# A two-layer block with paged attention, an int8 product and routed adapters: stores, a weight step and adapter matmuls moved

## The chip, the cores and the metric

One core of a Trainium2 chip runs the whole kernel. The metric is the device time of one execution in microseconds; the kernel before takes 129.36 us (median of 3 runs, 129.12 to 129.60). PE is TensorE (matmul), DVE VectorE, ACT ScalarE, POOL GpSimd, SP the engine that only issues transfers here. "q" behind an engine's name means its queue of transfer issues.

## The reference, cut to what matters

The input x is 4 batches of 256 tokens of width 256, float32.

```
# layer 0: attention over a paged cache, then an int8 product
q, k, v = x Wq, x Wk, x Wv;  q, k = rope(rms(q)), rope(rms(k))    # 8 heads, 4 key groups, 32 wide
k_blocks, v_blocks = caches with the 256 new rows written at positions kv_len .. kv_len + 255
o = softmax(q k^T / 16, keys of the last 128 positions) v;  y = o Wo
w_scale = max|weight| / 127;  w_q = clip(round(weight / w_scale), -128, 127)
y_scale = max|y| / 127;       y_q = clip(round(y / y_scale), -128, 127)
x = x + (y_q w_q^T) * y_scale * w_scale + bias
# layer 1: an adapted weight, then a small mixture
h = x W^T + (x A[a]^T) Bm[a]^T * s[a]          # a: one of 8 adapters of rank 16 for each batch
x = x + relu(h Wup^T) Wdown^T + sum(softmax(top2(h Wgate^T))) * (h Wexpert)
```

## The kernel before, in words

All tensors stay in SBUF. The tokens are 8 tiles of 128 (two for each batch b; m or n numbers the tiles). The work has a front and a repeating part.

In the front PE computes keys and values of each batch (`keys_values`) and the queries (the loop behind it, into `q_bank`). ACT squares and copies them out (`kv_copies`, `q_copies`), DVE normalises and rotates the keys into `kv_new`, and SP stores them (keys and values of a tile together, lines 307 to 309) into `kv_rows` in device memory. The old cache rows that the window needs are gathered by two indirect loads of the pool (line 349), copied by ACT (`old_part`, line 548) and stored by SP (line 303). DVE works out for each window position which row of `kv_rows` it is (`idx`, lines 841 to 908). The pool waits for the index and for all stores and then gathers 12 tiles (4 batches, 3 chunks, line 394).

For layer 1 the kernel forms, for each batch, a composed weight `w_comp[b]` = (W + adapter) times (Wup | Wexpert | Wgate). `projected_weight` and `projected_adapters` (PE) form W times and Bm times those; `adapter(b)` multiplies the A rows of all 8 adapters, of which ACT has zeroed the ones not chosen (`selected_adapters`, line 561), with `b_proj`; ACT copies the result (`adapter_part`, line 603) and the pool adds the unadapted part (`adapted_weight`, line 390).

The repeating part, for each tile: PE `scores`; ACT and DVE `fold` the two halves of a window of 256 into 128 columns (lines 609, 958); DVE `maximum` (965); ACT `exps` (619); DVE `normalise` (971, 972); PE `turn_probs`; ACT copies (627); the pool masks the older half (`older`, 429); PE `attend` and `output`; DVE `quantise`; PE `turn_rounded` and `int_product`; DVE `residual` (996, 1000); PE `turn_x1`, `expert`, `up`, `shared`; DVE `gate_in`, `gated`, `finished`; SP stores the output. `int_weight` makes the rounded weight once: DVE scales and rounds it by adding a large constant (938) and clamps it (940), PE turns it, ACT copies it.

The order of the work on each engine is written out by hand as a list of calls at the end of each engine's block (from lines 433, 666, 1027 and 1344). Every engine runs its own list strictly in order and waits on semaphores; eight PSUM banks (bA, bB, bT0, bT1 and the four of `ps_scores`) are handed round by that order.

## Time and profile before

| | us |
|---|---|
| median of 3 runs | 129.36 |
| the profiled execution | 129.06 |
| its span, first to last instruction | 127.3 |
| busy PE / DVE / ACT / POOL | 106.6 / 102.4 / 85.5 / 64.3 |

Busy time is the sum over an engine's instructions. A row of a timeline gives the start, the busy time of the instructions merged into it, engine, line, operation, what it writes and reads and how many; brackets say how long the engine stood idle before it and what ended that. Matmuls are recorded in several passes for one float32 product.

### The profile page before, as it was taken

Reading aid. Unit: us, or ns where it says so; the run is one execution under the profiler, and the core shown is the slowest. Engines: PE = TensorE matmul, PEld = TensorE weight load, DVE = VectorE, ACT = ScalarE, POOL = GpSimd, SP = SyncE. Lnnn points to the kernel's source line nnn. Section 1 sums busy time; section 2 is a strip of 40 time slices with the busy share of each in tenths; the row PEclk is TensorE's granted clock in tenths of the full one; section 3 lists DMA queues with packets and bytes.
Section 4 is the critical chain, followed back from the end, with each engine's and each line's share of the span. In section 5 each row is a group of like instructions: output and inputs, shape, how many; then the busy total and the mean of one; then the engine's idle time right before and its main releaser. Section 6 shows DMA issues by size and latency. Waiting matters only on the chain.

```text
span 127.3 us, 2323 instructions
## 1 busy us (share of the span) xinstructions
PE 106.6 (84%) x735; PEld 74.7 (59%) x735; DVE 102.4 (80%) x230; ACT 85.5 (67%) x271; POOL 64.3 (50%) x69
## 2 busy tenths in 40 slices
PE   6989999992969943159895985999998999999990
PEld 2378988461435431057554464776677687688880
DVE  0896699999967999995979999898969878647652
ACT  2747619996155999808998994979897594434330
POOL 8795970000577899805891799930620360550000
PEclk9999999999689999855999999999999999999999
DMA  3999997554042301000210000000000200200022
GB/s 98 299 364 253 184 295 255 136 199 184 1 117 88 115 9 31 10 5 0 68 58 0 0 5 0 3 0 5 0 0 3 88 0 0 82 0 8 0 82 82
DMA packets 6412, 9.95 MB, mean 78 GB/s; under 512 B 752, under 2 KB 5140, under 8 KB 6292
## 3 DMA queue, kind: packets, MB, share of 16 engines
q1 hardware_dynamic: 5008, 6.99, 17.6%
q0 software_dynamic: 704, 2.16, 6.4%
q10 hardware_dynamic: 688, 0.66, 1.6%
q8 instruction: 6, 0.10, 0.3%
q14 instruction: 6, 0.05, 0.1%
HBM read 7.12 MB, written 2.69 MB: 77 GB/s over the span
## 4 chain that ended last, share of the span: by engine, by line
PE 44%; DVE 29%; DMA 12%; ACT 8%; issue 3%; POOL 1%; SPq 1%; DVEq 0%; POOLq 0%
PE ps_spare L1111 15%; PE ps_turn L1111 12%; PE ps_scores L1111 9%; PE ps_turn L1114 7%; DMA kv_rows<-kv_new 5%; DVE probs L972 5%; DMA xT<-in_x_turned 4%; ACT probs L619 4%; DVE w_i L938 3%; DMA kv<-kv_rows,idx 2%; DVE folded L958 2%; DVE neg_max L965 2%; DVE xT L1000 1%; ACT folded L609 1%; PE ps_spare L1114 1%
## 5 line engine op out<-in xcount | busy, mean ns | idle before, releaser
L619 ACT ACTIVATE probs<-folded,neg_max 128x128 f32<-128x128 f32 x64 | 24.8, 394 | 0.0
L429 POOL TENSOR_SCALAR_AFFINE_SELECT turned<-turned 128x1024 f32<-128x1024 f32 x8 | 8.7, 1094 | 27.7 <-ACT turned L627 27.7
L394 POOL DMA_INDIRECT kv<-kv_rows,idx x12 | 12.1, 1007 | 17.6 <-DMA kv_rows<-kv_new 14.7
L1114 PE MATMUL ps_turn<-cst,probs 128*128 128x128 f32 x64 | 9.6, 299 | 4.6 <-DVE probs L972 4.6
L627 ACT COPY turned<-ps_turn 128x1024 f32<-128x1024 f32 x8 | 8.1, 1012 | 7.6 <-PE ps_turn L1114 7.4
L958 DVE COPY_PREDICATED folded<-cst,ps_scores 128x512 f32<-128x512 uint32 x16 | 11.0, 727 | 2.6 <-ACT folded L609 2.5
L972 DVE TENSOR_TENSOR probs<-probs,rden 128x1024 f32<-128x1024 f32 x8 | 12.5, 1557 | 0.3
L619 ACT ACTIVATION_READ_ACCUMULATOR probs<-folded,neg_max 128x1 f32 x64 | 12.3, 193 | 0.0
L1114 PEld LDWEIGHTS ps_turn<-cst,probs 128*128 128x128 f32 x64 | 7.9, 155 | 7.3 <-issue 6.1
L1111 PE MATMUL ps_scores<-w_qkv,xT 128*128 128x256 f32 x48 | 11.0, 382 | 0.4 <-DMA xT<-in_x_turned 0.4
L1111 PEld LDWEIGHTS ps_scores<-w_qkv,xT 128*128 128x128 f32 x48 | 9.0, 190 | 2.0 <-issue 0.9
L965 DVE TENSOR_REDUCE neg_max<-folded 128x8 f32<-128x1024 f32 x8 | 9.7, 1209 | 0.1
L609 ACT COPY folded<-ps_scores 128x512 f32<-128x512 f32 x16 | 8.9, 586 | 1.2 <-PE ps_scores L1111 1.1
L390 POOL TENSOR_TENSOR w_comp<-w_comp,w_proj 128x1024 f32<-128x1024 f32 x4 | 9.6, 2403 | 0.0
L1111 PE MATMUL ps_scores<-kT,qT 32*128 32x256 f32 x128 | 9.2, 406 | 0.0
L1111 PEld LDWEIGHTS ps_spare<-k_raw,w_comp 128*128 128x128 f32 x56 | 7.2, 191 | 0.7 <-issue 0.4
L1111 PE MATMUL ps_spare<-k_raw,w_comp 128*128 128x128 f32 x56 | 7.5, 277 | 0.0
L1111 PEld LDWEIGHTS ps_scores<-kT,qT 32*128 32x128 f32 x128 | 6.8, 201 | 0.6
L1111 PE MATMUL ps_spare<-ones 128*128 128x512 bf16 x15 | 5.5, 548 | 1.0 <-POOL ones L332 1.0
L1111 PE MATMUL ps_spare<-w_comp,k_raw 128*128 128x264 f32 x20 | 5.4, 392 | 0.2 <-ACT yT L641 0.2
L1111 PE MATMUL ps_spare<-w_rest,kv_new 128*128 128x256 f32 x16 | 4.2, 386 | 1.4 <-DVE xT L1000 1.4
L1111 PE MATMUL ps_scores<-b_proj,a_sel 128*128 128x512 f32 x8 | 5.2, 786 | 0.0
(237 smaller groups left out, 272.4 us busy)
## 6 DMA issues: line engine op xcount, KB each, us to landing
xT<-in_x_turned SPq DMA_DIRECT2D x4, 256.0 KB, 5.6
x_tok<-in_x SPq DMA_DIRECT2D x1, 1024.0 KB, 5.5
kv_rows<-kv_new SPq DMA_DIRECT2D x2, 512.0 KB, 6.3
w_rest<-in_w_rest SPq DMA_DIRECT2D x1, 904.0 KB, 11.9
out_x<-xT SPq DMA_DIRECT2D x3, 256.0 KB, 2.1
kv_rows<-turned SPq DMA_DIRECT2D x1, 576.0 KB
w_qkv<-in_w_qkv ACTq DMA_DIRECT2D x2, 256.0 KB, 4.2
w_rest<-in_w_rest SPq DMA_DIRECT2D x1, 512.0 KB, 12.0
```

Of the source, the lines that this page charges most:

```text
L390: pool.tensor_tensor(w_comp[:, b, :, 0:X_GATE], w_comp[:, b, :, 0:X_GATE], w_proj[:, :, 0:X_GATE], ALU.add).then_inc(pool_eff, 1)
L394: pool.indirect_dma_start(out=kv[:, b, c, :], out_offset=None, in_=kv_rows[:, :], in_offset=bass.IndirectOffsetOnAxis(ap=idx[:, c, b:b + 1 ...
L429: pool.affine_select(pT_old[:, m % 2, :, :], pT_all[:, m % 2, :, :], pattern=[[0, H], [-1, P]], compare_op=ALU.is_gt, fill=0.0, base=0, ch ...
L609: nc.scalar.copy(folded[:, n % 2, 4 * k:4 * k + 4, :], ps_scores[:, 2 * k:2 * k + 2, :].rearrange("p g (i k) -> p (g i) k", i=GS)[:, :, P: ...
L619: nc.scalar.activation(probs[:, n % 2, h, :], folded[:, n % 2, h, :], ACT.Exp, bias=neg_max[:, n % 2, h:h + 1], accum_out=den[:, n % 2, h: ...
L627: nc.scalar.copy(pT_all[:, m % 2, :, :].rearrange("p h t -> p (h t)"), ps_turn[:, :, :].rearrange("p k t -> p (k t)")).then_inc(act_pT, 1)
L938: last = dve.tensor_scalar(w_i[:, c, :], w_i[:, c, :], w_inv[:, c:c + 1], MAGIC, ALU.mult, ALU.add)
L958: dve.copy_predicated(folded[:, n % 2, 4 * k:4 * k + 4, :], cst[:, C_OLD:C_OLD + P].bitcast(U32).unsqueeze(1).to_broadcast([P, H // 2, P]) ...
L965: dve.tensor_reduce(neg_max[:, n % 2, :], folded[:, n % 2, :, :], AX.X, ALU.max, negate=True).then_inc(dve_max, 1)
L972: dve.tensor_tensor(probs[:, q, :, :], probs[:, q, :, :], rden[:, q, :].unsqueeze(2).to_broadcast([P, H, P]), ALU.mult).then_inc(dve_probs, 1)
L1111: return nc.tensor.matmul(out_, lhsT, rhs, start=start, stop=stop)
L1114: return nc.tensor.transpose(out_, in_, ident)
```

## The change

1. Stores. The values of all tiles are stored as soon as ACT has copied them, the keys in two stores of their own when DVE has them; the store of the old rows is issued by ACT right after its two copies, and these two copies come before ACT's first square root. The second part of `w_rest`, the bias row and `x_tok` are loaded after the first batch is gathered. PE forms the row tables before the third batch's keys and values; one multiply of the masks `m_ge`, `m_le` comes ahead of the keys on DVE.
2. Weight. DVE's `int_weight` stands ahead of `query_step(1)` and the first fold, and its clamp is left out.
3. Adapters. Each batch's chosen adapter rows (A, Bm and the scale) are gathered by one indirect load into 32 partitions for each batch (`ab_sel`, 16 of them live). PE turns the Bm part, and `adapters(d, pairs)` does the four batches as matmuls on 32 partitions, each into its own bank, once for each half d. ACT's four scaled copies go; its four copies of `w_comp` cover two batches and one half each.
4. The written order of all five engines is another, and banks are handed round otherwise. `POOL_NORM` is empty, so `normalise` stays on DVE.

```diff
-            sp.dma_start(lora_sb[:, :], lora).then_inc(lora_in, 16)
...
-            sp.dma_start(bias_bc[:, :], dram_view(bias_in, [[0, P], [1, D]])).then_inc(row_in, 16)
-
-            sp.dma_start(w_rest[:, :, W_O:], rest[:, :, W_O:]).then_inc(wrest_in[1], 16)
-            sp.wait_ge(old_in, 32)
-            sp.dma_start(x_tok[:, :, :], x.rearrange("b (u p) d -> p (b u) d", p=P)).then_inc(x_in, 16)
-
-            sp.wait_ge(act_old, 2)
-            sp.dma_start(kv_rows[NEW:, :].rearrange("(s o) c -> s o c", o=BLOCK), old_rows).then_inc(old_out, 16)
+            rows = kv_rows[0:NEW, :].rearrange("(p n) c -> p n c", n=NT)
             sp.wait_ge(act_kv, 2 * B)
-            rows = kv_rows[0:NEW, :].rearrange("(p n) c -> p n c", n=NT)
+            sp.dma_start(rows[:, :, P:], kv_new[:, :, P:]).then_inc(new_out, 16)
             for k in range(2):
                 sp.wait_ge(dve_k, k + 1)
                 tiles = slice(NT // 2 * k, NT // 2 * (k + 1))
-                sp.dma_start(rows[:, tiles, :], kv_new[:, tiles, :]).then_inc(new_out, 16)
+                sp.dma_start(rows[:, tiles, 0:P], kv_new[:, tiles, 0:P]).then_inc(new_out, 16)
+
+            sp.wait_ge(kv_end[0], 16)
+            sp.dma_start(w_rest[:, :, W_O:], rest[:, :, W_O:]).then_inc(wrest_in[1], 16)
+            sp.dma_start(bias_bc[:, :], dram_view(bias_in, [[0, P], [1, D]])).then_inc(row_in, 16)
+            sp.dma_start(x_tok[:, :, :], x.rearrange("b (u p) d -> p (b u) d", p=P)).then_inc(x_in, 16)
...
+            pool.wait_ge(dve_adapt, 1)
+            pool.indirect_dma_start(out=ab_sel[:, :], out_offset=None, in_=lora,
+                                    in_offset=bass.IndirectOffsetOnAxis(ap=ab_i[:, 0:1], axis=0)).then_inc(lora_in, 16)
...
+            pool.wait_ge(lora_in, 16)
+            link(pool.tensor_tensor(live[:, :], ab_sel[:, L_S:L_S + 1], cst[:, C_LIVE:C_LIVE + 1], ALU.mult))
+            pool.tensor_tensor(sel[:, :], cst[:, C_BMASK:C_BMASK + B], live[:, :].to_broadcast([P, B]),
+                               ALU.mult).then_inc(pool_sel, 1)
 
             pool.wait_ge(dve_idx, 1)
-            pool.wait_ge(new_out, 16 * 2)
+            pool.wait_ge(new_out, 16 * 3)
             pool.wait_ge(old_out, 16)
...
             gather(1, 2)
+            value_step(0)
             gather(2, 0)
             gather(2, 1)
+            gather(2, 2)
+            gather(3, 0)
             rotate_scale_q(2)
-            gather(2, 2)
-            value_step(0)
+            rotate_scale_q(3)
+            older(0)
+            gather(3, 1)
+            value_step(1)
             adapted_weight(0)
-            value_step(1)
-            older(0)
-            gather(3, 0)
-            value_step(2)
-            gather(3, 1)
+            older(1)
             gather(3, 2)
-            older(1)
...
+            old_part(0, old_k)
+            old_part(1, old_v)
+            act.wait_ge(act_old, 2)
+            act.dma_start(kv_rows[NEW:, :].rearrange("(s o) c -> s o c", o=BLOCK), old_rows).then_inc(old_out, 16)
             act.wait_ge(dve_var, 1)
             nc.scalar.activation(std[:, 0:NT * G], var[:, 0:NT * G], ACT.Sqrt).then_inc(act_std, 1)
-            act.wait_ge(old_in, 32)
-            old_part(0, old_k)
-            old_part(1, old_v)
+            act.wait_ge(pe_bT, 1)
+            nc.scalar.copy(b_turned[:, :, :].rearrange("p c k -> p (c k)"), ps_turn[:, 0, 0:D]).then_inc(act_bT, 1)
             q_copies(0)
...
-                nc.scalar.copy(b_proj[:, :], bS2)
+                act.wait_ge(pool_sel, 1)
+                nc.scalar.mul(b_proj[:, :], bS2, live[:, 0:1])
...
             q_copies(1)
-            selected_adapters()
             q_copies(2)
+            root_q0()
             projected_weight()
-            root_q0()
             projected_adapters()
             q_copies(3)
-            adapted_gates()
-            adapter_part(0, score_pair[1])
+            adapter_part(0, 0, [turn_pair, spare_pair])
+            adapter_part(0, 1, [turn_pair, spare_pair])
+            adapter_part(1, 0, score_pair)
             root_q()
-            queries(0, bA)
-            first_keys(bB)
-            last_keys(bB)
-            adapter_part(1, turn_pair)
+            first_keys(bA)
+            queries(0, bT1)
+            adapter_part(1, 1, score_pair)
+            nc.scalar.activation(exp_ahead[:, :], cst[:, 0:1], ACT.Exp)
             fold(0, 0)
             fold(0, 1)
-            nc.scalar.activation(exp_ahead[:, :], cst[:, 0:1], ACT.Exp)
-            adapter_part(2, spare_pair)
-            keys(1, bT0)
+            last_keys(bT0)
+            queries(1, bB)
+            adapted_gates()
+            keys(1, bT1)
+            exps(0, 0, H // 2)
             fold(1, 0)
             fold(1, 1)
-            queries(1, bB)
-            exps(0, 0, H // 2)
+            int_weight()
             exps(0, H // 2, H)
...
-                link(last)
-                dve.tensor_scalar(w_i[:, :, :], w_i[:, :, :], MAGIC + QMAX, MAGIC - QMAX - 1,
-                                  ALU.min, ALU.max).then_inc(dve_wround, 1)
+                last.then_inc(dve_wround, 1)
...
+            outside_sequence(0)
             variance_rest()
-            outside_sequence(0)
+            int_weight()
             query_step(1)
             fold(0, 0)
             fold(0, 1)
+            maximum(0)
             outside_sequence(1)
-            maximum(0)
             fold(1, 0)
             fold(1, 1)
             maximum(1)
-            int_weight()
             normalise(0)
...
+            pe.wait_ge(lora_in, 16)
+            pe.wait_ge(dve_rid, 1)
+            for c in range(DC):
+                last = turn(ps_turn[:, 0, c * P:(c + 1) * P], ab_sel[:, L_B + c * P:L_B + (c + 1) * P])
+            last.then_inc(pe_bT, 1)
             pe.wait_ge(wq_in, 16)
...
-            def adapter(b, pair):
-
-                pe.wait_ge(act_sel, b + 1)
+            def adapters(d, pairs):
+
                 pe.wait_ge(act_ww, 2)
-                for d in range(DC):
-                    last = mm(pair[:, d, :], a_sel[:, b, d * P:(d + 1) * P], b_proj[:, :], stop=(b in POOL_ADDS))
-                    if b not in POOL_ADDS:
-                        last = mm(pair[:, d, :], ident, w_proj[:, d, 0:X_GATE], start=False)
+                for b in range(B):
+                    rows = slice(b * RB, (b + 1) * RB)
+                    last = mm(pairs[b // 2][:, b % 2, :], ab_sel[rows, L_A + d * P:L_A + (d + 1) * P], b_proj[rows, :])
                 last.then_inc(pe_eff, 1)
```

The rest of the diff is the order of calls after the first tile on DVE, ACT, PE and the pool, with other banks.

## Rows read from the trace of the kernel before

**Rows 1.** The page: busy time, share of span, instructions; granted clock in 40 slices.
```profile
PE 106.6 (84%) x735; PEld 74.7 (59%) x735; DVE 102.4 (80%) x230; ACT 85.5 (67%) x271; POOL 64.3 (50%) x69
PEclk9999999999689999855999999999999999999999
```
**Rows 2.** Busy time by stage: stretch, length, engines, granted clock, DMA share, GB/s.
```profile
49.00:53.10 4.10, 0.84 (x6) 0.39 (x4) 4.03 (x4) 4.01 (x19) 4.09 (x4) 1.00 0.11 32
55.40:60.00 4.60, 4.60 (x31) 3.37 (x32) 3.53 (x5) 2.23 (x4) 1.38 (x2) 0.50 0.02 4
...
55.25:125.10 69.85, 64.19 (x519) 47.23 (x519) 56.49 (x132) 48.23 (x169) 30.90 (x23) 0.97 0.06 20
```
**Rows 3.** The chain that ended last: start, us, what.
```profile
25.26 6.99 DMA kv_rows<-kv_new
...
33.03 1.27 POOL kv L394
...
34.61 2.78 DMA kv<-kv_rows,idx
...
54.02 1.24 DVE probs L972
```
**Rows 4.** Timeline of ACT and SP's queue around the stores.
```profile
16.05 0.39 ACT L506 COPY kv_new<-ps_scores 128x256 f32<-128x256 f32 x1
19.42 1.88 ACT L548 COPY turned<-folded 36x2048 f32<-36x2048 f32 x1
23.13 0.33 SPq L303 DMA_DIRECT2D kv_rows<-turned  x1
```
**Rows 5.** Timeline of PE: adapter matmuls, and matmuls on 32 and 128 rows.
```profile
32.17 3.29 PE L1111 MATMUL ps_scores<-b_proj,a_sel 128*128 128x512 f32 x4
...
39.93 1.03 PE L1111 MATMUL ps_scores<-kT,qT 32*128 32x256 f32 x16
...
70.48 1.88 PE L1111 MATMUL ps_scores<-b_proj,a_sel 128*128 128x512 f32 x4
```
**Rows 6.** Issues of transfers: what, issuer, count, median us to landing.
```profile
out_x<-xT SPq DMA_DIRECT2D x3, 256.0 KB, 2.1
...
folded<-in_k_blocks,idx_h POOLq DMA_INDIRECT x1, 9.5
probs<-in_v_blocks,idx_h POOLq DMA_INDIRECT x1, 10.2
```
**Rows 7.** Timeline of PE in the front.
```profile
15.32 3.62 PE L1111 MATMUL ps_spare<-w_qkv,xT 128*128 128x256 f32 x16
...
25.66 3.12 PE L1111 MATMUL ps_scores<-w_rest 128*128 128x512 f32 x16
```
**Rows 8.** Timeline of ACT from the adapter projection to the first exponentials.
```profile
29.87 0.57 ACT L587 COPY b_proj<-ps_scores 128x512 f32<-128x512 f32 x1
...
35.50 1.01 ACT L603 COPY w_comp<-ps_scores 128x1024 f32<-128x1024 f32 x1 [2.84 <-PE ps_scores L1111]
...
41.04 1.07 ACT L609 COPY folded<-ps_scores 128x512 f32<-128x512 f32 x2
...
46.29 0.42 ACT L619 ACTIVATE probs<-folded,neg_max 128x128 f32<-128x128 f32 x1
```
**Rows 9.** The tile w_i: durations (min/median/max ns), first and last start.
```profile
L938 DVE TENSOR_SCALAR w_i<-w_i,w_inv x2: 873/1992/3111, 49.1 to 49.9; 128x256 f32<-128x256 f32 x2
...
L940 DVE TENSOR_SCALAR w_i<-w_i x1: 828/828/828, 53.0 to 53.0; 128x512 f32<-128x512 f32 x1
```
**Rows 10.** Timeline of DVE: the variance of the other queries.
```profile
33.26 1.75 DVE L854 TENSOR_REDUCE var<-q_sq 128x48 f32<-128x1536 f32 x1
```
**Rows 11.** Timeline of POOL: a query rotation's first and last step, and the first masking.
```profile
43.39 1.49 POOL L407 TENSOR_TENSOR rot_b<-q_raw,sin_q 128x256 f32<-128x256 f32 x2
...
47.56 1.05 POOL L414 TENSOR_TENSOR q_sq<-rot_a,rstd 128x512 f32<-128x512 f32 x1
...
58.45 1.09 POOL L429 TENSOR_SCALAR_AFFINE_SELECT turned<-turned 128x1024 f32<-128x1024 f32 x1 [4.87 <-ACT turned L627]
```

More of the change, by code:

```diff
@@ L422, in value_step, with normalise @@
                                    ALU.subtract).then_inc(pool_vd, 1)
+            def normalise(m):
+                q = m % 2
+                pool.wait_ge(dve_rden, POOL_NORM.index(m) + 1)
+                pool.tensor_tensor(probs[:, q, :, :], probs[:, q, :, :],
+                                   rden[:, q, :].unsqueeze(2).to_broadcast([P, H, P]), ALU.mult).then_inc(pool_probs, 1)
             def older(m):
@@ L1255, in turn_probs @@
             def turn_probs(m):
-                pe.wait_ge(dve_probs, m + 1)
+                if m in POOL_NORM:
+                    pe.wait_ge(pool_probs, POOL_NORM.index(m) + 1)
+                else:
+                    pe.wait_ge(dve_probs, m + 1 - sum(k < m for k in POOL_NORM))
                 for h in range(H):
@@ L1377, in _ @@
             pe.wait_ge(act_pT, 1)
+            attend(0, bT1)
+            pe.wait_ge(act_oT, 1)
             turn_probs(1)
+            output(0, bB)
+            scores(4)
+            pe.wait_ge(act_pT, 2)
+            queries(3, bT0)
             pe.wait_ge(act_qT, 3)
-            attend(0, bA)
-            pe.wait_ge(act_pT, 2)
-            output(0, bT1)
-            pe.wait_ge(act_kT, 4)
-            pe.wait_ge(act_oT, 1)
-            int_weight()
-            scores(4)
-            turn_rounded(0, bT0)
@@ L1404, in _ @@
-            int_product(1, bA)
-            pe.wait_ge(dve_yround, 2)
-            turn_x1(0, bB)
+            attend(1, bA)
+            pe.wait_ge(dve_yround, 1)
+            turn_rounded(0, bB)
+            pe.wait_ge(act_qT, 4)
+            turn_probs(2)
+            pe.wait_ge(act_oT, 2)
+            output(1, bA)
+            scores(5)
+            pe.wait_ge(act_pT, 3)
+            int_product(0, bT1)
+            pe.wait_ge(dve_yround, 2)
+            attend(2, bA)
+            pe.wait_ge(dve_x1, 1)
@@ L1407, in _ @@
+            turn_rounded(1, bT1)
+            turn_x1(0, bT0)
+            pe.wait_ge(act_yT, 1)
+            keys(3, bB)
             pe.wait_ge(act_oT, 3)
+            expert(0, bA)
+            pe.wait_ge(act_x1T, 1)
             pe.wait_ge(act_yT, 2)
             turn_probs(3)
+            pe.wait_ge(act_kT, 5)
+            output(2, bB)
+            scores(6)
+            pe.wait_ge(act_pT, 4)
+            up(0, bT0)
+            pe.wait_ge(dve_yround, 3)
+            turn_rounded(2, bB)
+            attend(3, bT1)
@@ new lines, in _ @@
+            output(5, bA)
+            pe.wait_ge(act_oT, 7)
+            turn_probs(7)
+            pe.wait_ge(dve_yround, 6)
+            output(6, bA)
+            pe.wait_ge(act_pT, 8)
+            turn_rounded(5, bT1)
+            pe.wait_ge(act_yT, 6)
+            attend(7, bT1)
+            pe.wait_ge(dve_moe, 5)
+            int_product(5, bB)
+            pe.wait_ge(dve_yround, 7)
+            turn_rounded(6, bA)
+            pe.wait_ge(act_oT, 8)
+            output(7, bT1)
+            shared(4, bT0)
```

485 lines of the change are left out of this document (224 added, 261 removed).

## The prediction

> **What bounds the kernel now.** I read, in this order, the page's busy line and clock line, busy time by stage, the chain that ended last, and then the timeline of each engine around the two places where the chain loses most. The page shows PE, DVE and ACT all busy for two thirds of the span or more, PE most, and a TensorE clock at full speed except around slices 10 and 16 to 18 [rows 1]. So no engine is the bound all the way. The stages show two halves [rows 2]. From 33 to 60 us PE works little or at the low clock: 0.84 us of work in 49.00 to 53.10, and a granted clock of 0.50 in 55.40 to 60.00, the lower of its two levels (1.2 GHz), after the idle time before it. In 55.25 to 125.10 PE is busy 64.19 of 69.85 us, DVE only 56.49, ACT 48.23: there PE is nearly the bound, with 5.7 us of gaps. The chain goes through the key store (6.99 us), the gather (1.27 issue, 2.78 landing), the first scores, and then through DVE's quantisation of the feed-forward weight [rows 9] into the first normalised probabilities at 54.02 [rows 3]. The question is what each part takes off the front, up to 55.25, and off the PE-bound rest.
>
> **Values ahead of keys, old rows on ACT's queue, other loads later.** Now the pool's gathers wait for two stores of 512 KB (keys and values) and one of 576 KB, all issued from 23 us on, 1.6 MB by 32.26. The values are in kv_new at 16.05 + 0.39 = 16.44 [rows 4], so their 512 KB can leave 8 us earlier; the old rows leave at about 21 instead of 23.13, since ACT copies them (1.88 each) before its std step. What is left behind the last key is 2 x 256 KB. The keys themselves come slightly earlier: PE turns the row tables before the third batch, which gives DVE its input 1.4 us sooner (12.25 less one batch of 1.7), but one DVE multiply (0.57) moves ahead of the keys, one 0.14 instruction is added and eight pool table operations now run beside more of DVE's instructions and delay them; together I put the last key at 24.8 against 25.26 [rows 3], bounds 24.4 and 25.8. The nearest rows for 256 KB are a landing of 2.1 us (an output store [rows 6]) and, from the other side, the present 6.99 [rows 3]: I take 3.6, giving 28.4. DVE's index is ready at 28.90 now and 27.9 then. The first gather starts near 29.0 instead of 33.03, 4 us earlier. But that lead is worth little by itself: keys of batch 0 would be there at 33.4, and what feeds the scores from the other side is not (below). I count it at zero; if the gather is as late as now, PE's first_keys waits at 37.5, within 0.5 us of where it would run anyway.
> The Trainium skill, "DMA: Bandwidth & Descriptors", section on queues, rings and completion order, says that a semaphore's write lands only after every earlier write of that DMA engine, across its queues. That speaks against the split: the small key stores would still be held by the old rows. By it the gather would begin between 29 and 33; as above the sum would not change by more than 0.5. No row before shows the two apart.
> x_tok, the bias and the second part of w_rest (1.66 MB) now leave after batch 0 is gathered, some 35.5, and at the 225 GB/s of the stores (1.6 MB in 7 us) land by 43. Their readers are the pool's bias step and output(0), at 55 or later: nothing. Gathers of batch 1 and 2 may be 1 to 2 us slower beside them, covered since batch 1 is needed at about 43 and its last gather is issued by 36.4.
>
> **The adapter front.** Now the adapter rows come by a plain load and ACT scales four copies (4 x 0.50); adapter(b) costs PE 3.29 us once at the low clock and 1.88 to 1.98 three times, the last in the PE-bound half at 70.48 [rows 5]. After, all four are eight matmuls on 32-partition row groups, each to its own bank. The trace has such a packing: the scores' 8 products on 32 rows x 256 columns (16 records) take 1.03, where 2 products on 128 rows x 512 columns (4 records) take 1.88, so one of 256 columns 0.47 [rows 5]: four row groups take little more time than one product. Four at 512 columns should then take 1.0, both halves 2.0; without any overlap 2 x 3.8, still less than the 9.0 of now. PE saves 1.4 to 7 in all, but in the front PE is not the bound; what counts is the 1.88 in the PE-bound half.
> The price: a third indirect load on the pool, issued at about 7.6, and PE now waits for it before the query projections. The two indirect loads beside it land 9.5 and 10.2 us after issue [rows 6]; with less queued ahead I take 9.4, landing at 17.0 (bounds 15.5 and 19). PE then turns two tiles (0.5) and starts the projections at 17.5 instead of 15.32, and the two projections behind them follow without a gap, so projected_adapters ends at 31.0 instead of 28.78 [rows 7]. ACT is behind them: b_proj at 31.1 instead of 29.87. From there ACT's own work to the first fold is: b_proj, b_gate, w_proj, q copies 2.6; w_comp three times 1.01, with adapters(0) of PE mostly behind the q copies; std, kT, qT 1.2; w_comp 1.0; the Exp table and its activation 1.5: together 9.3 plus 0.4 of waits, so fold(0) at 40.8 against 41.04 now [rows 8]. Now three waits stand in that stretch (2.84, 0.85, 1.46); they go, and the late front and table load, now behind the fold, use them up. Zero gain here, with 1.5 either way for the landing.
>
> **The weight quantised ahead of the first fold.** This is the largest term. Now DVE reaches int_weight at 48.0 and leaves at 53.87: 5.8 us, of which one of two equal 128x256 instructions takes 3.11 and the other 0.87, and the clamp 0.83 [rows 9]. The long one runs beside the pool's 2.33 us w_comp addition. After, the clamp is gone, and it sits at about 35.7 beside gathers; penalties of half that width take 0.33 to 0.46 there, so I take 0.4 each and 2.0 in all (bounds 1.4 and 5). The Trainium skill's "GPSIMD Engine Reference", section Specifications, says that GpSimd's SBUF interfaces are shared with VectorE for a DVE instruction in a 2-port mode or with two SBUF inputs; the trace agrees (3.11 against 0.87).
> DVE: variance_rest [rows 10] must wait for q_copies(3), 33.8 instead of 33.26; 1.8, then 2.0, then query_step 4.0: 41.6, where fold(0) starts now at 41.66. So the step is hidden in DVE's slack. Then outside_sequence(1) (1.3) is behind the maximum: neg_max ends at 44.1 instead of 45.4; ACT has queries(1), gates and keys(1) done by 44.1. Exponentials begin at 44.2 instead of 46.29 [rows 8]. Then 3.1 for the eight, 1.07 for fold(1), 0.94 for int_weight's two copies between them: 49.4, and probs(0) is written from 49.6 instead of 54.02. The front gains 4.4. What is late next is ACT, not DVE. PE's int_weight moves into PE's idle time (1.2 us less in the PE-bound half), which I leave out of the sum.
>
> **Pool order and the rest.** Both query rotations come before older(0). The first rotation takes 5.2 (43.39 to 48.61), the other, beside more of DVE's work, 6.3: from 42.2 the pool ends them at 53.2 to 54.7, and older(0) starts there instead of at 58.45 [rows 11]. PE needs it about 53.5, so it costs 0 to 1. ACT's and PE's order by row sums gives probs(1) at 55.6 instead of 56.6, probs(2) at 62 instead of 65.6, probs(3) at 68.7 instead of 73.6: the lead dips and comes back. The changed order of all engines has no price of its own that I can sum; its bound is PE's 5.7 us of gaps growing or shrinking. Value: zero, bounds -2 and +4.
>
> **Sum.** Profiled execution 129.06 (span 127.3, 1.76 around it). Minus 4.4 (front), minus 1.9 (adapter(3) out of the PE-bound half): 122.8. The profiled run is 0.3 below the median of 129.36, so 123.1.
>
> **Rivals.**
> A, the lead is partly given back: probs(1) leads by only 1 us, and PE gaps grow by 3 in an order where each queue waits for others. Then 126. For it: the 1 us; against: the bound engine after 55 us is PE and its work shrinks.
> B, the stores do not end earlier: the small key stores are held until the old rows have landed, and the gather starts at 33 as now. That is what the rule of "DMA: Bandwidth & Descriptors" in the Trainium skill would do. For it: all the 1.6 MB end together now. Against: the values leave 8 us earlier. 0.5 lost: 123.6.
> C, slower: the indirect adapter load holds PE's in-order queue ahead of the query projections. Everything to fold(0) moves one for one with its landing after 17.0, and the 6.3 us are gone at a landing of 23.3. At 25 the time is 131. For it: indirect loads took 10.2 us; against: that was with 1 MB more queued.
> D, more than summed: int_weight (1.2) off the PE-bound half, an earlier landing (1.5) and no low clock after 50 us (4.60 busy us at clock 0.50, half of it lost): up to 5 more, 119 to 121.
>
> **Chances.** Forecast with B, 121.5 to 125: 0.46. D: 0.17. A: 0.21. No change (A with a dip twice as long): 0.06. C and other slower: 0.10. About 0.5% is what a measurement of this kernel can tell from no change. The likeliest case's own range is 121.5 to 125; for 8 in 10 the range goes to D and A: 119.5 to 127.6. Faster by over 0.5%: 0.84; within: 0.06; slower: 0.10.
>
> **What would show it.** Right: the first kv gather before 30.5; PE's projections starting at 16 to 18.5; fold(0) on ACT at 40 to 42; the two w_i instructions under 1 us each, before fold(0); probs(0) written from 48.5 to 50.5; adapters(0) and (1) under 1.2 us each at the full clock; PE busy above 0.9 after 55. Wrong: a PE wait on ab_sel beyond 20; pool's older on the chain; w_i at 3 us again under a gather; probs(0) after 52.

## The result, and the profile after

Forecast were 123.1 us (119.5 to 127.6) and faster. Measured: 132.59 us median of 4 runs (132.02 to 133.76), against 129.24 for the kernel before, run beside it on the same chip: ratio 1.027, 95% interval 1.019 to 1.034. The changed kernel is slower by 3.3 us; whether by more than 2% the interval leaves open. Its profiled execution took 133.76 us, with a span of 132.0. (Here and below, medians are over all runs and ratios over the undisturbed ones alone, so that the two can differ, most in e6, by 1.6%.)

The page of the changed kernel (busy time; granted clock in 40 slices; two groups with busy time and mean ns of one) answers to [rows 1]:

```profile
PE 107.8 (82%) x737; PEld 76.4 (58%) x737; DVE 103.6 (78%) x229; ACT 84.9 (64%) x268; POOL 71.1 (54%) x72
PEclk9999999998599559959995899968999999999998
L991 DVE TENSOR_TENSOR probs<-probs,rden 128x1024 f32<-128x1024 f32 x8 | 15.1, 1890 | 0.3
L403 POOL TENSOR_TENSOR w_comp<-w_comp,w_proj 128x1024 f32<-128x1024 f32 x4 | 11.6, 2889 | 0.0
```

The same two groups in the kernel before, which were not among the rows ahead of the prediction:

```profile
L972 DVE TENSOR_TENSOR probs<-probs,rden 128x1024 f32<-128x1024 f32 x8 | 12.5, 1557 | 0.3
L390 POOL TENSOR_TENSOR w_comp<-w_comp,w_proj 128x1024 f32<-128x1024 f32 x4 | 9.6, 2403 | 0.0
```

Eight equal DVE instructions take 2.6 us more, four equal ones of the pool 2.0 more. Nothing in them was changed. PE has hardly more work than before (107.8 against 106.6, part of it at the low clock) and 4.7 us more span.

**Where the lead goes.** The start of the normalised probabilities, probs(m), read from DVE's timeline, marks each tile. All experiments but e11 are in the table, so that it need not be given again. Each row is one execution; that of e2 took 127.91 us, of e3 130.25, of e7 124.20 and of e9 132.03, 1 to 3 us off the medians given below:

| kernel | probs(0) | (1) | (2) | (3) | (5) | (7) | last DVE |
|---|---|---|---|---|---|---|---|
| before | 54.02 | 56.61 | 65.60 | 73.61 | 88.39 | 105.46 | 124.71 |
| after | 51.79 | 57.46 | 64.79 | 75.06 | 93.64 | 110.23 | 129.37 |
| e1 loads back | 49.20 | 55.51 | 63.52 | 73.58 | 91.61 | 107.64 | 126.74 |
| e2 loads behind batch 1 | 50.48 | 58.23 | 63.99 | 70.37 | 88.39 | 104.42 | 123.53 |
| e3 old order, late loads | 50.89 | 57.99 | 67.73 | 74.68 | 89.55 | 106.61 | 125.87 |
| e4 weight alone | 50.24 | 55.77 | 64.19 | 72.38 | 87.16 | 104.22 | 123.47 |
| e5 new front, old order | 50.22 | 58.52 | 68.24 | 74.95 | 89.81 | 106.86 | 126.12 |
| e6 stores alone | 54.24 | 56.84 | 65.31 | 73.64 | 88.42 | 105.48 | 124.73 |
| e7 changed, small additions | 49.55 | 55.89 | 63.20 | 69.58 | 84.67 | 100.69 | 119.79 |
| e8 before, small additions | 53.05 | 55.65 | 64.68 | 70.97 | 85.85 | 102.91 | 122.16 |
| e9 changed, additions placed | 50.53 | 57.48 | 66.09 | 72.73 | 87.82 | 103.84 | 127.65 |
| e10 weight, additions placed | 50.11 | 54.95 | 63.50 | 69.94 | 85.57 | 102.80 | 122.06 |
| e12 changed, placed again | 49.24 | 55.97 | 64.58 | 71.14 | 86.23 | 102.33 | 121.44 |
| e13 the same, late loads | 51.03 | 57.43 | 66.05 | 72.54 | 87.63 | 103.66 | 122.79 |
| e14 before, additions placed | 51.78 | 54.38 | 62.83 | 69.26 | 84.90 | 102.12 | 121.38 |

After leads by 2.2 us at probs(0), half of the 4.4 forecast; one tile later it is 0.85 behind, and at the end 4.7. So there are two questions: what eats the front, and what eats the rest.

**The front.** The timelines of SP's queue, PE and ACT in the changed kernel (start us, us, then what was waited for):

```profile
35.29 0.37 SPq L311 DMA_DIRECT2D w_rest<-in_w_rest  x1
35.70 0.47 SPq L312 DMA_DIRECT2D bias_bc<-in_bias_in  x1
36.21 0.43 SPq L313 DMA_DIRECT2D x_tok<-in_x  x1
...
43.20 0.87 PE L1133 MATMUL ps_turn<-cst,kv 128*128 128x128 f32 x3 [3.53 <-DMA kv<-kv_rows,idx]
...
44.97 0.59 ACT L540 COPY qT<-ps_spare 128x512 f32<-128x512 f32 x1 [4.22 <-PE ps_spare L1133]
45.98 0.43 ACT L638 ACTIVATE probs<-folded,neg_max 128x128 f32<-128x128 f32 x1
```

And the last gather of batch 1 in its chain of waits (start us, us):

```profile
35.98 7.09 DMA kv<-kv_rows,idx
```

Three plain loads leave as soon as batch 0 is gathered. The gather issued among them lands after 7.09 us instead of 2.78 [rows 3]; PE stands 3.53 us for its keys, and ACT, whose query copy is queued ahead of the exponentials, 4.22. The first exponential runs at 45.98 instead of the forecast 44.2 (46.29 before [rows 8]), though its maximum was there at 42.17 + 1.22 = 43.4.

**The rest.** DVE and the pool of the changed kernel side by side, twice (start us, us):

```profile
64.79 3.92 DVE L991 TENSOR_TENSOR probs<-probs,rden 128x1024 f32<-128x1024 f32 x1
65.25 2.36 POOL L383 TENSOR_TENSOR x_tok<-x_tok,bias_bc 128x1024 f32<-128x1024 f32 x1
68.85 1.06 PE L1133 MATMUL ps_turn<-cst,probs 128*128 128x128 f32 x8 [3.17 <-DVE probs L991]
...
81.48 2.49 DVE L991 TENSOR_TENSOR probs<-probs,rden 128x1024 f32<-128x1024 f32 x1
80.53 2.37 POOL L383 TENSOR_TENSOR x_tok<-x_tok,bias_bc 128x1024 f32<-128x1024 f32 x1
82.84 3.35 POOL L403 TENSOR_TENSOR w_comp<-w_comp,w_proj 128x1024 f32<-128x1024 f32 x1
84.40 2.07 DVE L1019 TENSOR_TENSOR xT<-kv_new,x_tok 128x256 f32<-128x256 f32 x1
```

Alone, the DVE product takes 1.23 us (so five of the eight in the kernel before, one of them in [rows 3]). Beside the pool's bias addition it takes 3.92, and PE waits 3.17 for it. It ends 1.10 us after the pool's addition does (68.71 and 67.61): that fits a DVE that stands still until the pool is through and only then does its work. The second pair shows the other direction too: the pool's second addition starts while DVE's product is running, and takes 3.35 instead of 2.36.

### The profile page after: what moved, and what is told of

Read it like the earlier page. It is cut to its first block, busy times and chain, and to the rows that moved or that the text cites. A ratio compares the mean times of both kernels' runs of the same rounds, so it can differ in the third digit from the quotient of the medians.

```text
span 132.0 us, 2324 instructions
## 1 busy us (share of the span) xinstructions
PE 107.8 (82%) x737; PEld 76.4 (58%) x737; DVE 103.6 (78%) x229; ACT 84.9 (64%) x268; POOL 71.1 (54%) x72
## 4 chain that ended last, share of the span: by engine, by line
PE 42%; DVE 22%; POOL 10%; ACT 10%; DMA 9%; issue 6%; POOLq 0%; DVEq 0%
PE ps_spare L1130 15%; PE ps_turn L1130 12%; DVE probs L991 6%; PE ps_scores L1130 6%; PE ps_turn L1133 6%; DMA kv<-kv_rows,idx 5%; ACT probs L638 3%; POOL kv L407 3%; DMA kv_rows<-kv_new 3%; PE ps_spare L1133 3%; POOL ang L363 2%; DVE xT L1019 2%; ACT turned L646 1%; POOL penalty L339 1%; DVE kv_new L1004 1%
## 5 line engine op out<-in xcount | busy, mean ns | idle before, releaser
L991 DVE TENSOR_TENSOR probs<-probs,rden 128x1024 f32<-128x1024 f32 x8 | 15.1, 1890 | 0.3
L1133 PE MATMUL ps_turn<-cst,probs 128*128 128x128 f32 x64 | 8.5, 275 | 7.1 <-DVE probs L991 6.0
L403 POOL TENSOR_TENSOR w_comp<-w_comp,w_proj 128x1024 f32<-128x1024 f32 x4 | 11.6, 2889 | 0.0
L1130 PE MATMUL ps_scores<-kT,qT 32*128 32x256 f32 x128 | 10.8, 464 | 0.0
L1130 PE MATMUL ps_spare<-w_rest,kv_new 128*128 128x256 f32 x24 | 7.7, 454 | 1.9 <-DVE xT L1019 1.3
L1130 PEld LDWEIGHTS ps_scores<-kT,qT 32*128 32x128 f32 x128 | 7.9, 235 | 0.9
L1130 PE MATMUL ps_spare<-w_comp,k_raw 128*128 128x264 f32 x24 | 6.5, 393 | 0.2 <-issue 0.2
L1130 PEld LDWEIGHTS ps_spare<-w_rest,kv_new 128*128 128x128 f32 x24 | 4.7, 212 | 2.9 <-DVE xT L1019 1.6
L1130 PE MATMUL ps_turn<-w_rest,rot_a 128*128 128x256 f32 x20 | 6.1, 434 | 0.1
L1019 DVE TENSOR_TENSOR xT<-kv_new,x_tok 128x256 f32<-128x256 f32 x8 | 5.4, 678 | 0.3
```

What stands on the lines that cost most here:

```text
L403: pool.tensor_tensor(w_comp[:, b, :, 0:X_GATE], w_comp[:, b, :, 0:X_GATE], w_proj[:, :, 0:X_GATE], ALU.add).then_inc(pool_eff, 1)
L991: dve.tensor_tensor(probs[:, q, :, :], probs[:, q, :, :], rden[:, q, :].unsqueeze(2).to_broadcast([P, H, P]), ALU.mult).then_inc(dve_probs, 1)
L1019: dve.tensor_tensor(x1[:, m % 4, :], z_tok[:, q, :], x_bias[:, m, :], ALU.add).then_inc(dve_x1, 1)
L1130: return nc.tensor.matmul(out_, lhsT, rhs, start=start, stop=stop)
L1133: return nc.tensor.transpose(out_, in_, ident)
```

## The experiments

Theory L: the late loads hold the gather of batch 1. Theory C: the pool's six big additions (four of w_comp, two of the bias; 2.36 us each) now meet DVE's products of two SBUF tensors. Theory O: the new order is slower of itself. Theory P: PE is not the bound, so that less PE work gives nothing.

**e1 and e2, the loads.** e1 puts them back; e2 leaves them late, but behind batch 1.

e1 (the three loads that stood behind batch 0 go with the wait):

```diff
+            sp.dma_start(bias_bc[:, :], dram_view(bias_in, [[0, P], [1, D]])).then_inc(row_in, 16)
+            sp.dma_start(w_rest[:, :, W_O:], rest[:, :, W_O:]).then_inc(wrest_in[1], 16)
+            sp.wait_ge(old_in[0], 16)
+            sp.wait_ge(old_in[1], 16)
+            sp.dma_start(x_tok[:, :, :], x.rearrange("b (u p) d -> p (b u) d", p=P)).then_inc(x_in, 16)
...
-            sp.wait_ge(kv_end[0], 16)
```

e2:

```diff
-            sp.wait_ge(kv_end[0], 16)
+            sp.wait_ge(kv_end[1], 16)
```

> The changed kernel with its three late loads (second part of w_rest, bias, x_tok) put back where they stood, the first two behind the integer weight's load and x_tok behind the two old-row gathers. Loads theory (they hold the last gather of batch 1 for 7.09 us, and PE then waits 3.53 and ACT 4.22): the gather lands within 3.5 us of its issue, probs(0) is written from 49 instead of 51.79, and the time falls by 2 to 4 us from 132.6 to about 129.5. Order theory (the loss lies in the order written for the repeating part, 78.0 us from probs(0) to the end against 71.1 before): probs(0) comes earlier but the end moves by under 1 us. The price of this edit: x_tok lands beside the stores, so the first gather may start 1 to 2 us later.

> The changed kernel with the three loads issued when batch 1 is gathered instead of batch 0. Loads theory: as for the loads put back, without the cost on the stores: last gather of batch 1 lands within 3.5 us, the time falls by 2 to 4 us to about 129.5; the loads now slow the gathers of batch 2, which PE needs only at 48.9. Order theory: under 1 us.

e1: 131.9 us, ratio 1.022 (1.011 to 1.033); its profiled span is 129.4 against 132.0, and probs(0) stands at 49.20, the forecast place. So L is right for the front, 2.6 us of span in these two executions. By the medians only 0.7 us are gained, less than the 2 to 4 expected; e13 below measures the price again. And from probs(0) to the last DVE instruction it takes 77.5 us, as after (77.6), where before takes 70.7: the larger part of the loss is elsewhere. e2: 130.89 (127.91 to 132.81), too wide a spread for a verdict; its trace shows the delay handed on: a gather of batch 2 landed after 8.8 us, and PE waited 1.72 for it. The same trace holds the plainest sight of theory C:

```profile
63.99 1.30 DVE L991 TENSOR_TENSOR probs<-probs,rden 128x1024 f32<-128x1024 f32 x1
65.01 2.52 POOL L383 TENSOR_TENSOR x_tok<-x_tok,bias_bc 128x1024 f32<-128x1024 f32 x1
```

The lists of the pool and of DVE are those of the changed kernel, but here the bias addition happened to start 1.02 us behind the product and not 0.46, and the product took 1.30 instead of 3.92. From probs(2) to probs(3) this execution needs 6.4 us, the changed kernel's 10.3; the collision at probs(4) is still there (2.50).

**e3 and e5, the old order behind the new front.** From the first normalised tile on, all four engines work in the order of before, in e3 with late loads, in e5 with the loads back.

```diff
             fold(3, 1)
-            attended(0, bT1)
-            exps(2, 0, H // 2)
             turned_probs(1)
+            attended(0, bA)
+            exps(2, 0, H // 2)
             exps(2, H // 2, H)
...
```

> The changed front with the order of before for everything from the first normalised tile on (ACT, DVE, PE, and the pool's whole list from the first gather), without adapter(3) and int_weight in it, the three loads as in the changed kernel. Order theory: the stretch from probs(0) to the end falls from 78.0 to about 70 (71.1 of before less the 1.9 of adapter(3)), and the time to 123 to 126. Loads theory: the late gather stays, and with it most of the loss: 129 to 132.

> The changed front (values first, adapter rows packed, weight ahead of the first fold) with w_rest's second part, the bias and x_tok loaded where they were before, and from the first normalised tile on the order of before on every engine. Theory 'late loads and order': the two costs add up, so both go: probs(0) at 49 to 50 as with the loads back alone, 75 us from there to the last DVE operation as with the old order alone, hence an end at 124.5 and a time of 125 to 127. Rival 'the gain is eaten anyway' (whatever leads at probs(0) is lost by the second tile, since PE or POOL holds it): the time is not under the 128.6 of the old order with late loads.

e3: 128.63, ratio 0.991 (0.986 to 0.997), in neither of the two ranges expected (123 to 126, 129 to 132). e5: 130.01, ratio 1.003 (0.999 to 1.008). My forecast for e5, that both gains add up to 125 to 127, missed; the rival's outcome, not under 128.6, came. Its timeline says why:

```profile
46.80 0.98 POOL L408 DMA_INDIRECT kv<-kv_rows,idx  x1 [0.15 <-issue]
...
50.00 0.87 PE L1134 MATMUL ps_turn<-cst,kv 128*128 128x128 f32 x3 [2.49 <-DMA kv<-kv_rows,idx]
51.21 1.92 PE L1131 MATMUL ps_scores<-kT,qT 32*128 32x256 f32 x16
...
58.52 1.67 DVE L992 TENSOR_TENSOR probs<-probs,rden 128x1024 f32<-128x1024 f32 x1
```

The pool's old order has a query rotation ahead of the last gather of batch 2, PE's new front has the keys of batch 2 ahead of the scores of tile 2, and ACT has the fold of these ahead of the exponentials of tile 1. Each half fits its own partner. So the two runs are no clean test of O; e5 shows only that a lead at probs(0) can be gone by probs(1) (58.52, where before has 56.61).

**e4, the weight step alone.** The kernel before, with the weight quantised on DVE ahead of the second query step, without the clamp.

```diff
+            outside_sequence(0)
             variance_rest()
-            outside_sequence(0)
+            int_weight()
             query_step(1)
...
```

> The kernel before with the weight step alone: DVE's int_weight ahead of query_step(1), its clamp left out, outside_sequence(0) and (1) moved as in the change. My prediction's largest term said that this takes 4.4 us from the front: without the late adapter front exps(0) would start at 44.5 to 46, probs(0) be written from 49.5 to 50 instead of 54.02, and the time be 125 to 127. Rival: the lead is lost again on ACT's order (exps(1), turned_probs), since PE's gaps are filled from other engines: 128 to 129.5.

e4: 127.62, ratio 0.988 (0.984 to 0.991): 1.6 us, not 4.4, and between the two ranges expected. Both quantising instructions take 0.61 us together, as hoped, and probs(0) starts at 50.24. But:

```profile
50.24 4.16 DVE L970 TENSOR_TENSOR probs<-probs,rden 128x1024 f32<-128x1024 f32 x1
...
50.95 2.35 POOL L390 TENSOR_TENSOR w_comp<-w_comp,w_proj 128x1024 f32<-128x1024 f32 x1
```

The pool's addition that had lengthened the weight step to 3.11 us [rows 9] is still there. It now lengthens what DVE does instead, probs(0), by 2.9.

**e6, the stores alone.** Values ahead of keys, old rows from ACT's queue, on the kernel before.

```diff
+            sp.dma_start(rows[:, :, P:], kv_new[:, :, P:]).then_inc(new_out, 16)
...
+            act.dma_start(kv_rows[NEW:, :].rearrange("(s o) c -> s o c", o=BLOCK), old_rows).then_inc(old_out, 16)
```

> The kernel before, with the one change that the values are stored ahead of the keys, the old rows are copied ahead of the first root and stored from ACT's queue. First gather at 29 to 30 instead of 33.03. Theory of the prediction (this lead is worth nothing by itself, since DVE's weight step stands before probs(0)): probs(0) at 53.5 to 54, time within 0.5 of before. Rival: the chain of waits went through the store and the gather, so the time falls by 1.5 or more.

e6: 129.08 against 129.28, 5 runs from 125.99 to 130.24, ratio 0.982 (0.974 to 0.990) from the two shortest (125.99 and 127.44); that is too little for a verdict, and neither the prediction's zero nor the rival's 1.5 us or more is excluded. Its profiled execution is one of the three longer ones: a span of 127.3, that of before, with the first gather at 30.54 instead of 33.03 and probs(0) at 54.24. In that execution the lead of the gather reaches nothing.

**e7 and e8, the additions made small.** The pool's six additions work on 4 columns of each row only; the rest of them is left out. All waits stay. e7 is the changed kernel with loads back, e8 the kernel before.

```diff
-                pool.tensor_tensor(w_comp[:, b, :, 0:X_GATE], w_comp[:, b, :, 0:X_GATE], w_proj[:, :, 0:X_GATE],
+                pool.tensor_tensor(w_comp[:, b, :, 0:4], w_comp[:, b, :, 0:4], w_proj[:, :, 0:4],
...
```

> The changed kernel with the three loads where they were before; left out is most of POOL's six big additions (four of w_comp, two of the bias): each works on 4 columns, so it takes part in all waits but hardly reads or writes. Theory 'POOL's additions and DVE's two-input products slow each other': probs(2) falls from 3.9 to 1.3 us and probs(4) from 2.5 to 1.3, and it is 4 to 6 us faster than with the loads back alone (127 or less), and within 1 us of the kernel before with the same left out. Theory 'order' (it is the sequence of the engines that costs): at most 2 us, and 3 us or more stay between the two.

> The kernel before, with most of POOL's six big additions left out in the same way (4 columns each). Theory 'collision': w_i 0.87 instead of 3.11, probs(2) 1.23 instead of 2.75 and probs(3) 1.23 instead of 2.09: up to 4.6 us of DVE, of which 2.2 are on the path to probs(0); time 125.5 to 127.5. Theory 'order' has no stake here beyond this.

e7: 126.19 (123.66 to 128.22); e8: 126.33 (126.09 to 126.50), ratio 0.979 (0.975 to 0.983). e7's runs spread widely, two at 123.66 and 124.20 (the profiled one) and three from 126.19 up. Without the additions the changed kernel is by its median level with the kernel before, and by its two shortest runs ahead of it. The additions cost the one 5.7 us by the medians (131.9 less 126.2, on two chips), 7.0 by the profiled executions (131.16 less 124.20), and the other 3.0. That decides for C; in neither reading is anything above 1 us left of O.

**e9 and e12, the additions placed.** The changed kernel with loads back, computing all, where each big addition waits until DVE has a product behind it and none right ahead. The diff is e12's; the second argument is the semaphore and count that the pool waits for. In e9 adapted_weight(0) has no such wait and adapted_weight(3) stands ahead of older(6).

```diff
-            adapted_weight(0)
+            adapted_weight(0, (dve_probs, 2))
             older(1)
             gather(3, 2)
-            bias(0)
+            bias(0, (dve_probs, 3))
...
+            adapted_weight(1, (dve_probs, 4))
             older(3)
             older(4)
+            bias(1, (dve_x1, 3))
+            adapted_weight(2, (dve_x1, 4))
             older(5)
             older(6)
+            adapted_weight(3, (dve_out, 4))
             older(7)
```

> The changed kernel with the three loads where they were, computing everything, but POOL's big additions stand where VectorE has no product of two SBUF inputs: bias(0) waits for probs(2), w_comp(1) for probs(3), bias(1) for the third residual, w_comp(2) for the fourth, w_comp(3) for the fourth finished tile. Theory 'collision': probs(2) and probs(4) near 1.3 us, and nearly all of what the same kernel gained with small additions comes back: 126 to 128 against 131.9 with the loads back alone. Rival 'the additions cost because POOL is late with them or with older rows': the waits only add to POOL's lateness, 131 or more.

> As the changed kernel with loads back and additions placed, with two of its places mended: w_comp(0) waits for probs(1), beside which it stood (3.19 instead of 1.22 us), and older rows (6) stand ahead of w_comp(3), behind which TensorE waited 2.84 us for them. Theory 'collision': nothing of the order's loss is left, 124.5 to 127, no more than 1 us from the 126.2 with small additions. Rival 'the new order is slower of itself': 128 or more.

e9: 131.0, ratio 1.006 (1.001 to 1.011); by its number the rival had won. The trace says otherwise. probs(2) to (4) are down to 1.2 to 1.5 us, and from probs(2) to probs(7) it takes 37.8 us, as with small additions (37.5), not the 44.1 of e1. The loss sits in two places of my own making:

```profile
57.48 3.19 DVE L996 TENSOR_TENSOR probs<-probs,rden 128x1024 f32<-128x1024 f32 x1
57.23 2.35 POOL L408 TENSOR_TENSOR w_comp<-w_comp,w_proj 128x1024 f32<-128x1024 f32 x1
...
101.48 2.35 POOL L408 TENSOR_TENSOR w_comp<-w_comp,w_proj 128x1024 f32<-128x1024 f32 x1 [6.51 <-DVE xT L1049]
103.78 1.09 POOL L454 TENSOR_SCALAR_AFFINE_SELECT turned<-turned 128x1024 f32<-128x1024 f32 x1
105.02 0.64 PE L1135 MATMUL ps_turn<-turned,v_diff 128*32 128x256 f32 x8 [2.84 <-POOL turned L454]
```

The last addition waited 6.51 us for DVE with the masking of tile 6 queued behind it, and PE waited 2.84 for that. Both mended, e12: 125.21 (124.30 to 126.82), ratio 0.964 (0.957 to 0.970), within the 124.5 to 127 expected and 1 us below the median of the small-additions run (its spread reaches lower). Its DVE and pool at probs(2):

```profile
64.58 1.22 DVE L996 TENSOR_TENSOR probs<-probs,rden 128x1024 f32<-128x1024 f32 x1
65.73 1.36 DVE L978 COPY_PREDICATED folded<-cst,ps_scores 128x512 f32<-128x512 uint32 x2
67.12 1.22 DVE L985 TENSOR_REDUCE neg_max<-folded 128x8 f32<-128x1024 f32 x1
...
65.89 2.39 POOL L386 TENSOR_TENSOR x_tok<-x_tok,bias_bc 128x1024 f32<-128x1024 f32 x1 [1.21 <-DVE probs L996]
```

The same addition of the pool stands beside a masked copy out of PSUM and a maximum of one input, and neither takes longer than elsewhere. One collision is left in e12, and no addition takes part in it. It is the pool's masking beside probs(6), which was there in the changed kernel and in e7 too, with the same 2.05 us:

```profile
92.36 1.09 POOL L454 TENSOR_SCALAR_AFFINE_SELECT turned<-turned 128x1024 f32<-128x1024 f32 x1 [1.42 <-ACT turned L651]
92.48 2.05 DVE L996 TENSOR_TENSOR probs<-probs,rden 128x1024 f32<-128x1024 f32 x1
```

**e13 and e14, what is left.** e13 is e12 with the late loads, so the changed kernel but for the pool's places. e14 is the kernel before with the pool's first two additions placed and nothing else.

```diff
             value_step(0)
-            adapted_weight(0)
             value_step(1)
...
-            bias(0)
+            bias(0, (dve_probs, 3))
+            adapted_weight(0)
             older(2)
```

> The same with w_rest's second part, the bias and x_tok behind the gathers of batch 0, as in the changed kernel, and so without any other difference from it than POOL's places. Theory 'late loads hold the gather of batch 1 and all behind it': 2 to 3 us slower than the kernel beside it. Rival 'their 2.6 us were hidden in the collisions': within 0.7 of it.

> The kernel before with nothing but POOL's places changed: w_comp(0) behind bias(0), and that behind probs(2). The weight step stays behind the second maximum. Theory 'the weight step's 5.8 us were mostly the collision': w_i 0.6 to 1.7 in all instead of 3.91, probs(0) at 51.5 to 52, and 126 to 127, so that the step moved ahead of the first fold is worth about 1 us (125.5) and not 4.4. Rival 'the step itself counts': 128 or more.

e13: 127.17, ratio 0.982 (0.976 to 0.988). e14: 126.48, ratio 0.982 (0.976 to 0.987). The late loads cost 2.0 us against e12 by the medians and 1.8% (2.3 us) by the ratios, in the lower part of what was expected; the last gather of batch 1 took 7.17 us again, PE waited 2.66 for it, and probs(0) is at 51.03 instead of 49.24. Six places in one queue, with no work more or less, turn the changed kernel from 132.6 into 127.2 (ratio 1.027 into 0.982), and two places turn the kernel before into 126.5.

**e10, the weight step with additions placed.**

```diff
+            int_weight()
             query_step(1)
...
-            bias(0)
+            bias(0, (dve_probs, 3))
+            adapted_weight(0)
```

> The kernel before with the weight step ahead of the first fold (the run of the weight alone), and POOL's first w_comp addition moved from beside probs(0) to behind bias(0), which waits for probs(2). Theory 'collision': probs(0) falls from 4.16 to about 1.6 us and probs(2) from 2.93 to 1.23, and the time from 127.6 to 124 to 126. Rival 'the lead at probs(0) is not on the path': 127.6 again, since the second tile waits for the exponentials of ACT (probs(1) at 55.5 or later as with the weight alone).

e10: 125.52 (124.78 to 127.92), ratio 0.964 (0.958 to 0.970). It beats both kernels, as e12 does, and the two can't be told apart: stores, packed adapters and the whole new order are worth 0.3 us between them by the medians of two chips, nothing by the ratios. Against e14 the weight step is worth 1.0 us by the medians and 1.8% (2.3 us) by the ratios; the two profiled executions (126.41 for e10, 125.73 for e14) don't show it.

**e11, the adapter product of batch 3.** The kernel before, leaving out nearly all of this product.

```diff
+                cols = 16 if b == 3 else X_GATE
-                    last = mm(pair[:, d, :], a_sel[:, b, d * P:(d + 1) * P], b_proj[:, :], stop=(b in POOL_ADDS))
+                    last = mm(pair[:, d, 0:cols], a_sel[:, b, d * P:(d + 1) * P], b_proj[:, 0:cols], stop=(b in POOL_ADDS))
```

> The kernel before, leaving out nearly all of TensorE's adapter product for batch 3 (16 of 512 columns each), which stands at 70.48 and takes 1.88 us. It measures the term -1.9 of the prediction by itself. Theory 'PE is the bound from 55 us on': 127.3 to 127.7 against 129.3. Rival 'PE's queue there waits for DVE's residual and probabilities anyway': within 0.5 of before.

e11: 129.51, ratio 1.000 (0.995 to 1.004). Taking 1.88 us out of PE there gives nothing. Theory P holds there, and the stages of the kernel before would have shown it, had they been cut finer than in [rows 2] (columns as there):

```profile
65.00:90.00 25.00, 21.36 (x201) 14.06 (x194) 23.19 (x43) 21.69 (x78) 15.66 (x11) 1.00 0.01 3
...
90.00:110.00 20.00, 19.58 (x152) 14.95 (x151) 16.30 (x41) 14.62 (x53) 6.33 (x6) 1.00 0.08 27
```

The timeline of PE there:

```profile
75.84 1.06 PE L1114 MATMUL ps_turn<-cst,probs 128*128 128x128 f32 x8 [0.37 <-DVE probs L972]
78.34 1.13 PE L1111 MATMUL ps_spare<-w_rest,kv_new 128*128 128x256 f32 x4 [1.44 <-DVE xT L1000]
```

DVE is the third figure of these lines, PE the first. In 65 to 90, where the adapter stood, DVE is busy 23.19 of 25 us and PE 21.36, and PE's next two waits are for DVE. PE leads from 90 us on (19.58 of 20).

## Why the prediction was wrong

Step by step, by its own terms:

- **Stores.** Right. The values left at 16.94, the first gather started at 29.54 ("near 29.0"), the key stores took 4.15 us for the 3.6 taken. That this lead is worth nothing by itself agrees with e6's trace, but e6's runs don't decide it.
- **Loads behind batch 0.** Failed: "Gathers of batch 1 and 2 may be 1 to 2 us slower beside them, covered since batch 1 is needed at about 43." The size was wrong (4.3 us slower), and so was the cover: it landed at 43.07, and PE, which wanted it after 39.7, had the queries of tile 1 behind it and ACT the exponentials of tile 0 behind those. I had listed the readers of what was loaded, not those who share the way with it. The term put at nothing was worth 2.0 us (e13 against e12).
- **Adapter front.** Right in its times: ab_sel held PE 1.33 us, projections from 16.62, b_proj at 30.12, the fold on ACT at 39.53 (forecast 40.8). The packed products ran side by side in two pairs of 0.70 and 0.96 us, 1.5 us from first to last, the next eight in 2.00. Both halves took longer than the 1.2 us at the full clock that was named as a sign: the granted clock was 0.72 in 31.6 to 33.2 and 0.50 in 32.8 to 35.0. No gain, as said.
- **Adapter(3) out of the PE-bound half, -1.9.** Failed: 0 (e11). The stage of 70 us averaged a part bound by DVE with a part bound by PE. The sign "PE busy above 0.9 after 55" did not come either: 63.95 of 74.00 us, 0.86.
- **Weight step, -4.4.** The mechanism was half right, the size wrong: 1.6 alone (e4), at most 2.3 with the additions placed (e10 against e14). Two reasons. Of the 5.8 us, 2.2 were the pool's addition, and I removed them with the step, though the addition stayed and met probs(0) (4.16 us) in e4. And probs(0) was not the mark to sum by: before, ACT went on with the exponentials of tile 1 while DVE was in the weight step, and probs(1) came 2.6 us behind probs(0). At probs(1) e4 leads by only 0.8.
- **Order, valued at zero within -2 and +4.** This is the step that turned a gain into a loss: a term of zero without a price for the pool's additions beside DVE's products. What these places cost, 2.8 us by the account below, is inside the bound, but it had no mechanism. The collisions are in the pool's list: the changed list puts bias(0) beside probs(2), bias(1) and two additions beside probs(4) and two residuals. The trace that I quoted for w_i had the price, and I applied it to one pair only; no pair behind it was looked up. After the additions are placed in both kernels the new order shows no loss.

The loss divided by runs: the collisions that the new places add, 5.4 (after less e13) less 2.6 (before less e14), 2.8; the late loads 2.0; all other parts together -1.3 (e12 less e14), where the forecast had -6.3: 3.5 us. These are differences along one chain of runs, so they must add up to after less before (3.3, or 3.5 with the before of e14's chip); the sum divides the loss and is no proof of the division. The first term compares two chips, and each is a difference of medians of runs that spread by 1 to 2.5 us. Not settled is how the -1.3 is shared among its parts: e10 leaves only tenths for the stores, the packing and the order together, and e14 has two of the pool's places moved where e12 has six.

Of the rivals, C (slower) had another cause, the adapter load holding PE, and that did not come. A (lead given back) came in form, with a price of 3 where the rest of the kernel lost 6.9 against probs(0). Rival B's outcome did not come: the small key stores landed at 28.76, not 33. Whether they were held by the old rows for a shorter time, no run shows.

The low clock alone was no cause. After has more of it (nine slices under 9 up to 90 us, five before in [rows 1]), but e12 has eight and is 3.9 us faster than before, and a run of the changed kernel with a mean granted clock of 0.948 still took 132.02 us, where one of the kernel before with 0.919 took 128.72. The line of e12:

```profile
PEclk9999999999778699955589999999999999999999
```

## What to carry to other kernels

When a queue is reordered, list for every long instruction of the pool what DVE will be doing beside it, and price each pair from a pair in the trace; an addition moved out of a product's way was worth about as much here as leaving its work out (e14 126.48, e8 126.33). A contention that lengthens a step doesn't go with the step: ask what it will meet next. Such a pair can turn on half a microsecond (e2), so that one trace may not show what the next run pays. And when loads are moved "to where nothing waits for them", look at what is in flight there, and cut the stages of a profile until one engine leads in each before taking work off that engine.

## What the runs showed of the hardware

**DVE and the pool take turns, not shares.** A product of 128x1024 with both inputs in SBUF and 1.22 us of its own ended 1.09 to 1.10 us after the pool's 2.36-us addition in four places: after (68.71 and 67.61), before (68.35 and 67.26), e1 (67.45 and 66.36), e9 (60.67 and 59.58), whether its record began 0.70 us behind the pool's (before) or 0.47 ahead (e1). The Trainium skill, "SBUF — State Buffer", section "SBUF: two separate sides", calls the shared ports an exclusive lock: whichever starts first has them for the whole instruction and the other fully blocks. The trace agrees on the lock, both ways (3.92 for 1.23 on DVE, 3.35 for 2.36 on the pool). By the starts of the records it does not agree on who wins: DVE's product began 0.46 us ahead of the pool's addition in the changed kernel and 0.71 ahead in e4, and lost both times; in e2 it began 1.02 ahead and took 1.30, the addition 2.52. Whether the ports are taken at the start of a record no run shows. The same page of the Trainium skill says (section "Who interferes with whom") that a DVE instruction with at most one SBUF input outside the 2-port modes does not contend; that agrees with the maximum and the masked copy above (1.22 and 1.36 for two).

**A gather among plain loads.** With 1.66 MB of plain loads issued from 35.29 on, the gather issued at 35.98 took 7.09 us; in e2, where they stand behind batch 1, one took 8.8, against 3.0, the median of the twelve gathers in the kernel before. The stretch of the changed kernel by busy time (columns as in [rows 2]):

```profile
35.00:43.20 8.20, 3.72 (x35) 2.84 (x36) 7.72 (x17) 5.56 (x11) 6.78 (x8) 0.92 0.88 245
```

The same stretch of e12, with the loads early:

```profile
35.00:43.20 8.20, 6.83 (x54) 4.52 (x54) 7.40 (x18) 7.05 (x14) 6.78 (x7) 0.73 0.33 87
```

Beside a DMA share of 0.88 and 245 GB/s PE did 3.72 us of work, beside 0.33 and 87 GB/s 6.83. The gather landed at 43.07; by their own times to landing (4.2, 5.7 and 9.3 us) w_rest and the bias, issued ahead of it, landed before it and x_tok behind it.
